# Group norm and a 7x7 depthwise convolution: the transposes of channel n+2 between the two halves of channel n's convolution, and an earlier norm chain

**Profile.** One profiled execution on the slowest core, in us unless ns is written; L12 is line 12 of the kernel. 1 busy time (PEld: TensorE's weight loads), 2 busy tenths in 40 slices (PEclk: granted clock), 3 DMA queues, 4 the chain that ended last, 5 costly groups with the idle time before them and its releaser, 6 DMA issues.

```text
span 1258.2 us, 37862 instructions
## 1 busy us (share of the span) xinstructions
PE 1183.2 (94%) x14676; PEld 1168.1 (93%) x14676; DVE 1138.9 (91%) x1726; ACT 1044.6 (83%) x1195; POOL 1040.8 (83%) x1463
## 2 busy tenths in 40 slices
PE   1799999999999999999999999999999999999998
PEld 1699999999999999999999999999999999999997
DVE  8799999999999999999999999999999999999965
ACT  2688888888888888888888888888888888888886
POOL 5688888988888988888988888888888888888885
PEclk9999999999999999999999999999999999999999
DMA  8998989898989898989888989888989888898543
GB/s 316 341 347 318 330 320 333 323 321 323 328 321 343 316 328 317 333 318 338 320 326 317 332 321 337 315 322 329 326 327 332 320 324 328 324 330 327 191 180 155
DMA packets 139493, 396.18 MB, mean 315 GB/s; under 512 B 19402, under 2 KB 31147, under 8 KB 139316
## 3 DMA queue, kind: packets, MB, share of 16 engines
q1 hardware_dynamic: 138660, 393.43, 85.8%
q10 hardware_dynamic: 656, 0.34, 0.1%
HBM read 238.13 MB, written 155.58 MB: 313 GB/s over the span
## 4 chain that ended last, share of the span: by engine, by line
PE 68%; DVE 11%; POOL 8%; issue 5%; ACT 4%; DMA 2%; SPq 1%; ACTq 0%; POOLq 0%
PE cps L823 28%; PE tps L795 23%; PE cps L834 14%; DVE xL L681 3%; POOL xin L526 3%; DVE bns L653 3%; ACT xT L559 3%; POOL xin L447 2%; PE tps L792 2%; DVE triple L658 2%; ACT y L565 2%; POOL z L455 2%; DVE xin L688 1%; DVE spread L661 1%; POOL zr L476 1%
## 5 line engine op out<-in xcount | busy, mean ns | idle before, releaser
L823 PE MATMUL cps<-band,xT 122*128 122x168 f16 (+1 forms) x6912 | 618.9, 234 | 1.2 <-DMA rband<-rest_strip 1.2
L526 POOL TENSOR_TENSOR xin<-xin,y 128x490 f32<-128x490 f32 x383 | 437.5, 1142 | 165.7 <-ACT y L565 152.0
L681 DVE TENSOR_TENSOR xL<-tps,xT 120x1152 f16<-120x1152 f32 x384 | 515.0, 1341 | 3.3 <-ACT xT L559 3.3
L823 PEld LDWEIGHTS cps<-band,xT 122*128 122x128 f16 x6912 | 505.6, 97 | 1.9 <-DMA rband<-rest_strip 1.4
L559 ACT ACTIVATE xT<-tps 120x1280 f16<-120x1280 f32 x384 | 470.9, 1226 | 19.6 <-PE tps L792 16.8
L795 PE MATMUL tps<-ident,z 128*120 128x128 f32 x3456 | 441.6, 273 | 18.6 <-DVE xL L681 16.3
L795 PEld LDWEIGHTS tps<-ident,z 128*120 128x120 f32 x3456 | 374.3, 137 | 25.0 <-issue 19.9
L653 DVE BATCH_NORM_STATS2 bns<-xin 128x6 f32<-128x448 f32 x672 | 386.5, 613 | 7.5 <-DMA xin<-in_x_dram 7.5
L552 ACT ACTIVATE z<-xin,norm 128x720 f32<-128x720 f32 x384 | 377.6, 984 | 13.1 <-POOL xin L447 13.0
L565 ACT ACTIVATE y<-cps,chan 128x490 f32<-128x490 f32 x383 | 256.6, 670 | 149.1 <-PE cps L834 149.1
L834 PE MATMUL cps<-band,xL 122*128 122x168 f16 (+1 forms) x3456 | 372.9, 234 | 1.4 <-DVE xL L681 1.4
(11 more groups left out here) (75 smaller groups left out, 182.9 us busy)
## 6 DMA issues: line engine op xcount, KB each, us to landing
out_dram<-xin SPq DMA_DIRECT2D x380, 392.0 KB, 3.8
xin<-in_x_dram SPq DMA_DIRECT2D x192, 560.0 KB, 6.2
xin<-in_x_dram SPq DMA_DIRECT2D x192, 476.0 KB, 6.9
band<-taps_strip SPq DMA_DIRECT2D x96, 252.0 KB
rband<-rest_strip SPq DMA_DIRECT2D x96, 78.8 KB
band<-taps_strip SPq DMA_DIRECT2D x186, 4.5 KB
band<-bias_strip SPq DMA_DIRECT2D x96, 5.2 KB
out_dram<-xin SPq DMA_DIRECT2D x4, 196.0 KB, 2.3
```

The source lines that it names most:

```text
L526: nc.gpsimd.tensor_tensor(xs, xs, y[:, i % 2, :].rearrange("p (r w) -> p r w", w=WIDTHS[1]), ALU.add).then_inc(sum_done, 1)
L681: nc.vector.tensor_tensor(xL[0:KP, i % 3, :], tps[0:KP, i % 2, 0:NT * P], xT[0:KP, i % 3, 0:NT * P], ALU.subtract).then_inc(lo_ready, 1)
L823: nc.tensor.matmul(dst[:, :, col:col + cols], xT[0:KB, i % 3, t * P:(t + 1) * P], mats[part][:, :, 0:cols], start=(t, part) == (spans[h][0 ...
```

**Old kernel.**

| | before |
|---|---|
| time, median of 3 | 1260.17 us |
| profiled execution, its time and span | 1260.03 us, 1258.2 us |
| PE, PEld busy | 1183.2 us (94%), 1168.1 us (93%) |
| DVE, ACT, POOL busy | 1138.9 us (91%), 1044.6 us (83%), 1040.8 us (83%) |
| DMA | 396.18 MB, mean 315 GB/s |
| granted TensorE clock | 0.999 of full speed |

**Computes.**

```
def _L0_conv_ref(x, w77, b77, w53, b53, w35, b35, w7w, w7h, w5w, w5h):
    ...
    bias = (b77 + b53 + b35)[None, :, None, None]
    out = dwconv(x, w77, 3, 3) + dwconv(x, w53, 2, 1) + dwconv(x, w35, 1, 2) + dwconv(dwconv(x, w7w, 0, 3), w7h, 3, 0) + dwconv(dwconv(x, w5w, 0, 2), w5h, 2, 0) + bias
    return out
def _gn(v, G=32, eps=1e-5):
    ...
    return ((g - m) / jnp.sqrt(s + eps)).reshape(v.shape)
...
x = x + _L0_conv_ref(_gn(x), L0_conv_w77, ...)
```

**Patch.** In step n TensorE now convolves half 0 of channel n, transposes channel n+2, and convolves half 1. VectorE's low part of a step goes ahead of the aggregation; the norm chain runs one channel earlier (except in group 0), with two more statistics in the group before. GpSimd makes the low part of the rest right behind its high part. At the start the first x load goes ahead of the small loads that are left on SyncE's queue, VectorE takes the first chunk's statistics ahead of the weights, three scalings are fused into their neighbours, and GpSimd's zeroing and rest strip are reordered.

```diff
-    LATE = 3
+    LATE = 2
-    N_SMALL = 5
-    N_EARLY = 2 * PER
+    N_SMALL = 8
+    N_EARLY = 16
-    SPREAD_AT = 5
-    VAR_AT = 5
-    ROOT_AT = 5
-    RECIP_AT = 6
-    SCALE_AT = 6
+    SPREAD_AT = 4
+    VAR_AT = 4
+    ROOT_AT = 4
+    RECIP_AT = 5
+    SCALE_AT = 5
...
-            for dst, src, n in small[N_SMALL:]:
-                load_small(sp, dst, src, n)
             for e in range(AHEAD):
+                if e == 1:
+                    for dst, src, n in small[N_SMALL:]:
+                        load_small(sp, dst, src, n)
...
                         normalise_last(g2, i2)
                         if i2 % CHUNK == 0:
                             rest_high(g2, i2 // CHUNK)
+                            rest_low(g2, i2 // CHUNK)
                     if n < LAST:
...
-                    if there and i2 % CHUNK == 0:
-                        rest_low(g2, i2 // CHUNK)
-                    if i == SCALE_AT and not last_group(g):
+                    if i - late == SCALE_AT and not last_group(g):
...
+            for s in range(PER):
+                statistics(0, s)
             dve.wait_ge(weights_loaded, 160)
...
-            link(nc.vector.tensor_tensor(kmax[:, :], kmax[:, :], bia[:, 1, :], ALU.max))
-            link(nc.vector.tensor_scalar(kmax[:, :], kmax[:, :], 1e-30, None, ALU.max))
+            link(nc.vector.scalar_tensor_tensor(out=kmax[:, :], in0=kmax[:, :], scalar=1e-30, in1=bia[:, 1, :], op0=ALU.max, op1=ALU.max))
...
-                    if more[1] and i == LATE:
+                    if more[1] and i - late == LATE:
                         last.then_inc(stat_step, 1)
-                        aggregate(g + 1)
                     g2, i2, there = later(g, i, 2)
                     if there:
                         low(g2, i2)
+                    if more[1] and i - late == LATE:
+                        aggregate(g + 1)
...
-            def convolve(g, i, share):
+            def convolve(g, i, share, ahead):
...
                     else:
+                        if ahead:
+
+                            transpose(*later(g, i, 2)[0:2])
                         wait(pe, y_ready, n)
...
                     ahead = there and (g, i) != (0, 0)
-                    if ahead:
-                        transpose(g2, i2)
                     if i % CHUNK == 0:
                         pe.wait_ge(band_loaded[i // CHUNK], (g + 1) * N_BAND * 16)
-                    convolve(g, i, i == SPREAD_AT and not last_group(g))
+                    convolve(g, i, i - late == SPREAD_AT and not last_group(g), ahead)
```

More of the change, by code:

```diff
@@ L419, in _, with zero_slot @@
             nc.gpsimd.memset(rstrip[:, :, :, :, :, :].bitcast(fp32), 0.0).then_inc(rstrip_zeroed, 1)
-            for j in range(1, XRING):
+            def zero_slot(j):
                 nc.gpsimd.memset(xin[:, j, :, 0:HALO], 0.0).then_inc(slots_zeroed, 1)
                 nc.gpsimd.memset(xin[:, j, :, HALO + PIX:SLOT], 0.0).then_inc(slots_zeroed, 1)
[L424 to L430, removed]
             pool.wait_ge(ident_ready, 1)
@@ L441, in _ @@
                                   ones_at[CONST_AT:P, 1:2].unsqueeze(2).to_broadcast([P - CONST_AT, 3, P])).then_inc(const_ready, 1)
+            pool.wait_ge(const_ready, 1)
+            for j in range(1, XRING - 1):
+                zero_slot(j)
+            pool.wait_ge(rstrip_zeroed, 1)
+            pool.wait_ge(strip_ready, 1)
+            for part, kind in enumerate((0, 1, 0)):
+                for w in range(REST):
+                    taps = strip[:, IR - TAPS:, :, kind, OW - TAPS + PAD - w:]
+                    filled = nc.gpsimd.tensor_copy(rstrip[:, part, w, IR - TAPS:, :, 1:1 + TAPS - PAD + w], taps)
+            filled.then_inc(rstrip_ready, 1)
+            pool.wait_ge(rstrip_ready, 1)
+            zero_slot(XRING - 1)
             def pads(g, k, side):
@@ L493, in scale_and_shift @@
                 nc.gpsimd.tensor_scalar(nrm[:, 1:2], nrm[:, 0:1], mv[:, 0:1], -1.0, ALU.mult, ALU.mult).then_inc(norm_ready, 1)
-            pool.wait_ge(const_ready, 1)
             pool.wait_ge(outside_ready, 1)
@@ L513, in steps @@
             def steps(g):
+                late = 1 if g == 0 else 0
                 for i in range(CG):
@@ L616, in steps @@
                     if not last_group(g):
-                        if i == ROOT_AT:
+                        if i - late == ROOT_AT:
                             standard_deviation(g + 1)
@@ L712, in _ @@
                                                 op0=ALU.mult, op1=ALU.max))
-            link(nc.vector.tensor_tensor(kmax[:, :], kmax[:, :], bia[:, 1, :], ALU.max))
-            link(nc.vector.tensor_scalar(kmax[:, :], kmax[:, :], 1e-30, None, ALU.max))
+            link(nc.vector.scalar_tensor_tensor(out=kmax[:, :], in0=kmax[:, :], scalar=1e-30, in1=bia[:, 1, :], op0=ALU.max, op1=ALU.max))
             link(nc.vector.reciprocal(krec[:, :], kmax[:, :]))
-            link(nc.vector.tensor_scalar(krec[:, :], krec[:, :], KSCALE, None, ALU.mult))
-            link(nc.vector.tensor_tensor(kabs[:, :, :], flat, krec[:, :].unsqueeze(2).to_broadcast([NB, CHUNK, 49]), ALU.mult))
+            link(nc.vector.scalar_tensor_tensor(out=kabs[:, :, :], in0=flat, scalar=KSCALE,
+                                                in1=krec[:, :].unsqueeze(2).to_broadcast([NB, CHUNK, 49]), op0=ALU.mult, op1=ALU.mult))
             dve.wait_ge(strip_zeroed, 1)
@@ L724, in _ @@
             nc.vector.tensor_scalar(chcol[:, :], kmax[:, :], 1.0 / (KSCALE * XSCALE), None, ALU.mult).then_inc(chcol_ready, 1)
-            link(nc.vector.tensor_tensor(bia[:, 0, :], bia[:, 0, :], krec[:, :], ALU.mult))
+            link(nc.vector.scalar_tensor_tensor(out=bia[:, 0, :], in0=bia[:, 0, :], scalar=KSCALE, in1=krec[:, :], op0=ALU.mult, op1=ALU.mult))
             link(nc.vector.tensor_copy(bhi[:, :], bia[:, 0, :]))
@@ L729, in _ @@
             dve.wait_ge(sums_ready, 2)
-            for s in range(NSTAT):
+            for s in range(PER, NSTAT):
                 last = statistics(0, s)
@@ L747, in steps @@
                 first = g == 0
+                late = 1 if first else 0
                 more = [g + d < GROUPS for d in range(3)]
@@ L750, in steps @@
                     pieces = [(1, s) for s in range(PER, NSTAT)] + [(2, s) for s in range(N_EARLY)]
-                    a, b = NSTAT - PER, LATE + 1
+                    a, b = NSTAT - PER, LATE + late + 1
                     upto = [a * (i + 1) // b if i < b else a + N_EARLY * max(0, i - 5) // (CG - 6) for i in range(CG)]
@@ L756, in steps @@
                 for i in range(CG):
-                    if more[1] and i == SPREAD_AT:
+                    if more[1] and i - late == SPREAD_AT:
                         dve.wait_ge(half_done[0], g * CG + i + 1)
@@ L761, in steps @@
                     first_half(g, i)
-                    if more[1] and i == VAR_AT:
+                    if more[1] and i - late == VAR_AT:
                         variance(g + 1)
-                    if more[1] and i == RECIP_AT:
+                    if more[1] and i - late == RECIP_AT:
                         reciprocal(g + 1)
```

**After the run.** The edit saved 1.7% of the run time.

The changed kernel took 1238.93 us (median of 4 runs, 1237.68 to 1240.68), beside 1260.3 us for the kernel before on the same chip: a ratio of 0.9831, 95% interval 0.9813 to 0.9848. The prediction was 1240 us, 1222 to 1253 us.

What follows compares the result with a forecast made beforehand. The prediction took TensorE to bound the kernel at 3.01 us a step. Of 37 us of removed waits some 16 stay, and the start gives 3: 1260 - 16 - 3 = 1241 us; predicted 1240 us, 1222 to 1253 us.

Steps and rivals of the forecast that it cites:

- What bounds it: TensorE, 3.01 us a step: Repeating stretch: TensorE bounds the kernel, a step without a wait takes 3.01 us, 384 of them 1156 us.
- Two waits of 20.4 and 16.3 us go, 37 us: Inside the groups: TensorE's waits for GpSimd's low part of the rest (20.4 us) and VectorE's low part (16.3 us) go.
- The copy comes later, the first half has little to spare, and the aggregation makes TensorE wait about 0.6 us a group, 18 us in all: One step per group: copy 0.4 us later, 0.7 us to spare, 1.30 us aggregation ahead of first half; some 18 us lost.
- 0.1 us a group more for the reciprocal: Norm chain in each group: the reciprocal's square root follows the later copy, costing 0.1 us more a group.
- The start gets 3 us shorter: Start, where fused steps and earlier loads meet a DMA queue full from 12 us on: 3 us less.
- The strongest way to the other side: the copy fills ScalarE's step, and every step grows: All 384 steps: later copy adds 0.1 us each beyond returned waits, net 19 us, about 1279 us; slower had chance 0.07.

**Why the prediction was right, and which of its terms were not.**

The main cause, outright: the kernel lost two waits of TensorE, worth about 45 us, and got a new one that costs about 23 us. With the transposes put back ahead of the step and the rest of the change kept it took 1215.65 us; as changed, 1238.93 us; before, 1260.3 us. The 45 us come without the new place of the transposes: from the order of operations on VectorE, which brings 18 us alone, and from GpSimd's order, the earlier norm chain and the new start, which were not tried one by one there. The transposes between the halves, which name the change, make the gain smaller. Moved alone, they remove both waits too, but make two new ones that cost more: 1265.13 us.

- *What bounds it: TensorE, 3.01 us a step.* Right. Wherever no wait falls, a plain step takes 3.01 or 3.02 us in every one of these traces. With the transposes back a group takes 36.39 us, that is eleven such steps and one of 3.19 us, which also holds the two matmuls that share the norm's statistics.
- *Two waits of 20.4 and 16.3 us go, 37 us.* Both went: 0.2 us is left of the wait for the rest, and the transposes' wait for the low part is not in the list. But the term was too small, since a wait costs more than the idle time listed. The step with a wait of 0.41 us in the trace of before ran from 624.02 to 627.61 us, 3.59 us, so 0.58 us more than a plain one. The step with a wait of 0.64 us for the rest ran from 642.90 to 646.78 us, 3.88 us, so 0.87 us more. These are the two waits in the timeline of before:

```profile
627.61 1.17 PE L795 MATMUL tps<-ident,z 128*120 128x128 f32 x9 [0.41 <-DVE xL L681]
...
644.69 0.27 PE L792 MATMUL tps<-ident,zr 128*120 128x128 f16 x1 [0.64 <-POOL zr L476]
```

  A group fell from 37.84 us to 36.39 us with the transposes back, 1.45 us, where the listed idle time was 1.15 us. The low part ahead of the aggregation brings 18 us by itself (1241.85 us with only that). That the place does it is not shown: in that kernel the spread, the aggregation's last operation, on 12 elements, also fell from 0.63 to 0.17 us, and I estimate from these rows that 0.46 us less ahead of the low part would have covered the 0.41 us of the wait in the old order too. The rest goes with the wait for GpSimd's low part of the rest, which that kernel still has with 20.4 us. Putting that operation early within its step, as the change also does, counts for nothing beside the other parts: put back in the changed kernel, 1238.99 us. With the transposes back the early place, the earlier chain or both removed the wait; which of them does it there was not tried.
- *The copy comes later, the first half has little to spare, and the aggregation makes TensorE wait about 0.6 us a group, 18 us in all.* The wait came as forecast, at the first half behind the aggregation, with 0.57 us, and it costs 37.09 - 36.39 = 0.70 us a group. What the prediction did not see is what the wait is made of. It took the aggregation's 1.30 us from the trace of before as a fixed price. But some 0.5 us of it is a 12-element operation standing still: the spread took 0.70 to 0.72 us in 30 of 32 groups of the changed kernel, each time ending 0.02 us behind a GpSimd operation that had begun 0.2 us before it, and 0.17 us in all groups of the kernel with the aggregation ahead of the low part, where the GpSimd operation beside it was about to end. With the spread moved to GpSimd, and the aggregation and the transposes left where the change puts them, the kernel took 1220.19 us. The other way out is the aggregation ahead of the low part, with the transposes still between the halves: 1217.35 us. VectorE waits for the copy there, and the spread is short. So the transposes' place costs 23 us only together with the late aggregation and its stretched spread; in these two kernels it costs 5 and 2 us.
- *0.1 us a group more for the reciprocal.* It did not come. VectorE waits 38.2 us in all for the square root, 1.2 us in each group, but in a step with one statistic, and no wait of TensorE follows. In the kernel with the transposes moved and nothing else, the reciprocal falls into a step with two statistics, and there TensorE does wait, 0.38 us. That kernel took 1265.13 us, 4 us more than before, where I had expected a small gain.
- *The start gets 3 us shorter.* Wrong: up to the 25th channel the changed kernel was 0.5 us behind. The first x load was issued at 1.65 us instead of 3.13 us, and the first statistics began at 10.32 us instead of 13.92 us. But VectorE idled 6.69 us for them, and the work on the weights, now behind them, began at 14.02 us instead of 4.47 us. So the first group's aggregation began 0.4 us later. These are the aggregation before, and the first statistics and the aggregation after:

```profile
26.27 0.72 DVE L658 BATCH_NORM_AGGREGATE triple<-bns 128x2 f32<-128x126 f32 x1
```

```profile
10.32 3.78 DVE L660 BATCH_NORM_STATS2 bns<-xin 128x6 f32<-128x448 f32 x7 [6.69 <-DMA xin<-in_x_dram]
...
26.68 0.72 DVE L665 BATCH_NORM_AGGREGATE triple<-bns 128x2 f32<-128x126 f32 x1
```

  Behind that the transposes' place costs time as well: the 13th channel's y ended at 85.87 us before, 86.75 us after, and 84.79 us with the transposes back. Which wait takes these 2 us was not tried.
- *The strongest way to the other side: the copy fills ScalarE's step, and every step grows.* It did not happen. The copy waits 0.33 us for its transposes in a plain step, and the step stays at 3.01 us.

That the total came out within 1.1 us of the forecast is in part luck, since errors cancel: the removal was some 8 us larger than its term of 37 us, and against that stand 2 us more given back than 21 us and a start that gave nothing where 3 us were counted (what it did is contained in the 45 and the 23 us).

**What to carry to other kernels.**

An operation that nobody waits for soon (here the aggregation) belongs where its engine idles, not right ahead of one that the bounding engine needs. One exchange of two operations brought 18 us of 1260 us here, though it also let a 12-element operation finish 0.46 us sooner, and which of the two counted is open. Where the best place is changes when another operation of the same loop moves. Before a short operation's time is carried into a sum, look at what ran on the neighbouring engine: 0.17 us or 0.71 us for the same 12 elements is no property of the operation. A change with many parts should be taken apart even when it pays: the part that it was named for cost 23 us, because of what it met on VectorE.

**What the runs showed of the hardware.**

The spread, a VectorE operation with two SBUF operands, stood still beside a GpSimd operation that reads SBUF and was already running, and that shows as its own longer duration, not as a wait: it took 0.17 us free, 0.63 us before, 0.71 us after, and 1.13 us with the transposes moved alone, each time ending within 0.03 us behind GpSimd's operation. The Trainium skill says in "SBUF — State Buffer", section "Who interferes with whom", that such an instruction contends with a GpSimd instruction that reads SBUF, since its second input comes through the shared read interface. The traces agree. This is the pair in the kernel before (625.03 + 1.13 = 626.16 us, 625.56 + 0.63 = 626.19 us):

```profile
625.03 1.13 POOL L526 TENSOR_TENSOR xin<-xin,y 128x490 f32<-128x490 f32 x1 [0.35 <-ACT y L565]
...
625.56 0.63 DVE L661 TENSOR_TENSOR spread<-quarter,triple 128x12 f32<-128x12 f32 x1
```

Which of the two began first made the difference here. With the transposes moved alone GpSimd's operation began 0.03 us before the spread, and the spread stood still for the whole of it. With the transposes put back in the changed kernel GpSimd's next operation began 0.01 to 0.02 us behind the spread in 29 groups, and the spread took 0.17 or 0.21 us although that operation ran on beside it:

```profile
601.87 0.21 DVE L668 TENSOR_TENSOR spread<-quarter,triple 128x12 f32<-128x12 f32 x1
601.88 0.90 POOL L455 TENSOR_SCALAR xin<-xin,inside,norm 128x672 f32<-128x672 f32 x1
```

At the start of the kernel before, a two-input operation on 4 elements took 0.16 us beside a GpSimd memset, and the tensor_scalar on 4 elements behind it 2.70 us, up to the end of the second memset that ran beside it (8.68 + 1.77 = 10.45 us):

```profile
6.96 1.77 POOL L422 MEMSET xin<- 128x2016 f32 x1
...
7.58 0.16 DVE L714 TENSOR_TENSOR kmax<-kmax,bia 96x4 f32<-96x4 f32 x1
7.78 2.70 DVE L715 TENSOR_SCALAR kmax<-kmax 96x4 f32<-96x4 f32 x1
8.68 1.77 POOL L421 MEMSET xin<- 128x2016 f32 x1
```

So which of VectorE's operations stand still depends on what GpSimd does: the one with two inputs ran through beside an operation that only writes, the tensor_scalar did not. The same section of the Trainium skill states both: the two-input instruction does not contend with one that only writes, and a tensor_scalar can enter a 2-port mode when its operands meet the conditions for it, and contends with GpSimd there. These rows agree with it. The 2.70 us came again as 2.48 and 2.57 us in the two other kernels with this start, each time ending 0.02 us behind the same memset. Not every tensor_scalar is held: one on a single element took 0.15 us with the transposes put back, beside a GpSimd operation that had begun 0.36 us before it and ended 0.11 us behind it.
